# Local attention: the transposes of a tile's first exponents placed ahead of the products with V of the unit before

**Trace summary.** The page is one execution under the profiler, slowest core; times in us unless marked ns, Lnnn a source line. Parts: engine busy times, 40 slices in busy tenths (PEclk is TensorE's granted clock), DMA queues, the critical chain, the costliest instruction groups (busy, mean ns, idle before and its releaser), DMA issues. The chain is left out here.

```text
span 3052.4 us, 52391 instructions
## 1 busy us (share of the span) xinstructions
PE 2902.0 (95%) x18140; PEld 1912.7 (63%) x18141; DVE 1750.9 (57%) x4996; ACT 1471.0 (48%) x4052; POOL 703.6 (23%) x896
## 2 busy tenths in 40 slices
PE   8979999996999997999969999999999999999997
PEld 4547777774656654777746666565666656566664
DVE  5546666664222224777757465673756647475664
ACT  5546666663111113666636456363644636364562
POOL 5511112211000003333213122230322213132221
PEclk9989999997999998999989999999999999999999
DMA  4473323231000002111030111201111020111102
GB/s 131 125 255 81 102 57 105 61 119 34 23 21 24 21 15 59 34 41 42 19 100 20 52 35 32 68 10 49 37 46 54 16 72 10 42 58 52 33 12 75
DMA packets 154213, 170.98 MB, mean 56 GB/s; under 512 B 34081, under 2 KB 142933, under 8 KB 149749
## 3 DMA queue, kind: packets, MB, share of 16 engines
q1 hardware_dynamic: 149173, 149.38, 16.7%
q0 software_dynamic: 4800, 18.49, 1.8%
HBM read 104.72 MB, written 54.71 MB: 52 GB/s over the span
## 5 line engine op out<-in xcount | busy, mean ns | idle before, releaser
L2098 POOL TENSOR_TENSOR s_rn<-s_ssm,s_mhalf 128x16 f32<-128x16 f32 x66 | 191.6, 2903 | 381.8 <-DVE s_ssm L2630 381.8
L2722 DVE CUSTOM_DVE_ANT_0 s_SBE<-s_SC,s_mask,s_rn 128x256 f32<-128x256 f32 (+1 forms) x512 | 208.0, 461 | 119.5 <-ACT s_SBE L2482 81.3
L1688 ACT ACTIVATE s_E<-s_SC,s_mn 128x154 f32<-128x154 f32 x512 | 194.5, 392 | 141.0 <-DVE s_mn L1735 141.0
L1246 PE MATMUL s_A<-gate_up,s_XT 128*128 x560 | 254.7, 598 | 2.9 <-ACT s_XT L1299 2.9
L2482 ACT ACTIVATE s_SBE<-s_SBE,s_nm 128x256 f32<-128x256 f32 (+1 forms) x512 | 247.4, 492 | 16.0 <-DVE s_nm L2722 16.0
L2169 PE MATMUL s_QK<-s_wqkv,s_XTA 128*128 128x512 f32 x528 | 251.6, 605 | 1.5 <-DMA s_wqkv<-in_wqkv 1.5
L943 ACT ACTIVATE s_E<-s_E,s_pm 128x1178 f32<-128x1178 f32 x128 | 162.4, 1270 | 46.3 <-DVE s_pm L1069 46.3
L1305 ACT ACTIVATE s_SG<-s_A 128x512 f32<-128x512 f32 x70 | 41.8, 597 | 296.2 <-PE s_A L1246 296.1
L838 PE MATMUL s_T<-ident,s_E 128*128 128x128 f32 (+1 forms) x1280 | 178.3, 278 | 1.5 <-ACT s_E L943 1.1
L1316 DVE COPY s_HT<-s_T 128x512 f32<-128x512 f32 x70 | 48.4, 692 | 222.8 <-PE s_T L1261 222.8
L2297 PE MATMUL s_QK<-s_HN,s_w 128*128 128x512 f32 x384 | 175.9, 594 | 0.3
(11 more groups left out here) (321 smaller groups left out, 6447.6 us busy)
## 6 DMA issues: line engine op xcount, KB each, us to landing
scratch_regions<-s_zero SPq DMA_DIRECT2D x32, 516.0 KB, 6.0
s_w<-in_w SPq DMA_DIRECT2D x9, 1368.0 KB
s_wqkv<-in_wqkv SPq DMA_DIRECT2D x8, 1536.0 KB, 7.3
s_X<-in_x SPq DMA_DIRECT2D x64, 128.0 KB, 2.7
gate_up<-in_gate_up SPq DMA_DIRECT2D x8, 1024.0 KB, 19.1
scratch_x<-s_X SPq DMA_DIRECT2D x64, 128.0 KB, 2.1
s_wo<-in_wo SPq DMA_DIRECT2D x9, 512.0 KB, 7.4
s_X<-scratch_regions SPq DMA_DIRECT2D x35, 129.0 KB, 2.1
```

Source lines behind the costliest of these rows:

```text
L1246: ins = pe.matmul(A[u % 2][:, n, :], XT[:, s % 2, k, :], GU[:, bass.ds(groups[s], 1), (e * DC + k) * 2 + n, :].rearrange("p a n -> p (a n) ...
L1688: a.activation(E[:, g % 2, k, i * NCTX:(i + 1) * NCTX], SC[g % 2][:, k, i * NCTX:(i + 1) * NCTX], ACT.Exp, scale=-1.0, bias=mn[:, g % 2, 2 ...
L2098: gp.tensor_tensor(rn[:, n % 2, :, :].rearrange("p h a -> p (h a)"), ssm[:], mhalf[:], ALU.pow).then_inc(rn_ready.sem, 1)
L2722: ins = v.tensor_tensor_reduce(SM[:, g % 2, h, skip:], SC[:, h % 2 * 512 + h // 2 * 2 * P + skip:h % 2 * 512 + (h // 2 + 1) * 2 * P], mask ...
```

**Starting point.**

| | before |
|---|---|
| time, median of 3 runs | 3051.93 us (3048.6 to 3052.45) |
| the profiled execution | 3054.24 us, its span 3052.4 us |
| TensorE (PE) busy | 2902.0 us, 95% of the span |
| weight loads (PEld) | 1912.7 us, 63% |
| VectorE (DVE) | 1750.9 us, 57% |
| ScalarE (ACT) | 1471.0 us, 48% |
| mean granted TensorE clock | 0.979 |

**Reference program.**

```python
def local_attention(q, k, v):              # WINDOW = 128, 8 heads of 64
    bq = q.reshape(b, h, w, WINDOW, d) * QK_SCALE
    bk, bv = look_around(bk), look_around(bv)   # own window and the one before
    sim = jnp.einsum('bhwid,bhwjd->bhwij', bq, bk)
    mask = (i < j) | (i > j + WINDOW) | (j == -1)
    sim = jnp.where(mask, -jnp.finfo(sim.dtype).max, sim)
    attn = jax.nn.softmax(sim, axis=-1)
    out = jnp.einsum('bhwij,bhwjd->bhwid', attn, bv)
    return out.reshape(b, h, n, d)
```

**Change tried.** In the loop over tiles, `turn_e(2n)` on TensorE moves from behind `times_v(2n-1)` to in front of it, and on ScalarE `keep_e(2n)` moves in front of `keep_r(2n-1)`. Tile 0 has no products of a unit before, so 7 of the 8 tiles of a pass are concerned. The instructions stay the same.

```diff
@@ TensorE
                         for n in range(N):
                             scores(2 * n + 1)
+                            turn_e(2 * n)
                             if n:
                                 times_v(2 * n - 1)
-                            turn_e(2 * n)
                             if n and n + 2 < N:
                                 query_key(n + 2, 0)
@@ ScalarE
                         for n in range(N):
+                            keep_e(2 * n)
                             if n:
                                 keep_r(2 * n - 1)
-                            keep_e(2 * n)
                             if n + 2 == N:
                                 keep_x(n - 3)
```

**Forecast.** The prediction took TensorE to be the limit in the local layers. Added shape changes of 9.5 us less 2.4 us won gave +7.1 us on 3051.93, so 3059 us, range 3052 to 3064.

**After the run.** Run time stayed within half a per cent, up by 0.18%.

The changed kernel took 3058.32 us (median of 10 runs, 3054.52 to 3060.46), the kernel before 3051.47 us (median of 10). The ratio is 1.0018, 95% interval 1.0010 to 1.0026: about 5.5 us slower by the ratio (3.1 to 7.9); the two medians are 6.85 us apart. The profiled execution took 3058.74 us, with a span of 3056.9 us against 3052.4.

What follows compares the result with a forecast made beforehand.

Steps and rivals of the forecast that it cites:

- The price of a change of shape: TensorE, local layers: one more array shape change per place costs 0.17 us, taken between 0.15 and 0.19.
- The number of places: Reordered places on TensorE: 7 of the 8 tiles in each of 8 layer passes, 56, all counted as paying.
- The gain: Seventh tile: ScalarE empties the exponents' bank earlier, so the turn of the queries wins 0.3 us, 2.4 us in 8 passes.
- The new wait of the transposes for x1: Early transposes wait for x1: no cost, since x1 is done at 1991.36 and the scores end at 1991.88.
- The forecast sum: Whole kernel: 9.5 us of added shape changes less 2.4 us won, +7.1 us.
- The chances: Whole kernel: slower by over 0.2% 0.60, within 0.2% 0.32, faster by over 0.2% 0.08.
- the cost term: TensorE in the local layers: 56 places at 0.17 us for one more shape change each, 9.5 us.
- The way to the other side: Change from transposes to products hidden behind the copies' earlier ends: only the 2.4 us won remains, 3049.5 us.

**Why the prediction was right, and where its terms were off.**

The main cause, shown: in the local attention TensorE is the limit, and the new order makes it change the array's shape four times instead of three between two groups of whole-array work. From a unit's scores to the next whole-array product such a place takes 3.48 us instead of 3.33, because eight transposes take 1.02 us behind the scores and took 0.87 behind other whole-array work. With TensorE's order changed alone in five of the eight tiles, the kernel took 4.3 us more (ratio 1.0014, medians 3054.95 and 3051.01), where four places of 0.15 us in 8 passes give 4.8. With the two transposes of the denominators put ahead of the products instead, and the exponents' transposes left where they were, it took 16 us more (ratio 1.0052), for 14 such places a pass. And with the two put ahead of the products in the changed kernel, where the number of changes of shape stays the same, it took 4.6 us over the kernel before, against 5.5 for the changed kernel, the intervals overlapping almost wholly.

Point by point:

- That TensorE is the limit there, and that the change adds only a change of shape: right. Of the engines' busy times TensorE's alone grew by more than 0.2 us, by 5.6 us of 2902.
- The price of a change of shape was taken as 0.17 us, between 0.15 (two transposes behind products, by the rate of eight) and 0.19 (eight scores passes set beside eight transposes). It measured 0.15, the first: the eight transposes of exponents take 0.87 us behind others of their shape and 1.02 behind scores or products. The second compared two kinds of work, and no run shows scores without a change ahead of them.
- The number of places was taken as 56, 7 tiles in 8 passes; 48 cost something. In the second tile the added 0.15 us is swallowed: there TensorE waited before for VectorE's rotation of queries and keys (the query product behind the reordered pieces took 1.85 us, elsewhere 1.72), and from the tile's scores to the second half of the next queries and keys it is 5.70 us in both traces. So this term was 48 times 0.15, or 7.2 us, and not 9.5.
- The gain, 0.3 us in the seventh tile because the bank comes free earlier, measured 0.26: from the end of the reordered pieces to the feed-forward product that follows the turned queries and keys it was 1.48 us and is 1.22. In 8 passes that is 2.1 us, not 2.4. The wait for the bank did go, but it is not what set the gain: in all 8 passes of both traces that product's weight load starts 0.07 to 0.08 us after ScalarE's copy of its normalized input ends, so the 0.26 us is how much sooner that copy came. The prediction did not name this wait; that its 0.3 came so near is in part luck.
- The new wait of the transposes for x1, the residual sum that is read from their bank, was said to cost nothing: right, x1 is done 0.47 us before the load that needs it.
- The sum by measured terms is 7.2 - 2.1 = 5.1 us; the trace has 5.2 us in eight passes, and the repeated runs 5.5 (3.1 to 7.9). The forecast sum was 7.1. The chances leaned to slower by over 0.2%, and the ratio, 1.0018, lies just inside that bound, with an interval that crosses it. Of the 2.3 us by which the cost term was too large, the eight second tiles make up 1.4 us and the lower price the rest; either alone would have brought the sum under 0.2%.
- The way to the other side, a change of shape hidden behind earlier copies, didn't come: the copies did end earlier, and the place still took 3.48 us.

The prediction did not ask what ScalarE's half does. Put in alone it cost 6 us, by the traces all of it in the last two tiles, where TensorE waited for what ScalarE now copied later; put in only in the five tiles before them it showed no cost (3050.45 against 3051.01). TensorE's half alone cost 17 us. Both together cost 5.5, because each takes the other's waits away. The two halves don't add up, so undoing one of them was no measure of the other; only the runs confined to the second to sixth tiles, where neither half brings a new wait, were.

The Trainium skill, page "TensorEngine Tiling (Array Packing)", section "Tiling Modes", says that a change of tiling mode, unlike a change of tile within one mode, makes TensorE drain. The trace agrees that such a change costs TensorE time: eight transposes take 1.02 us behind scores or products and 0.87 behind work of their own shape. The page gives no price, and that the time is spent as a drain is not shown by any run here.

**What to carry to other kernels.**

Where TensorE is the limit, read its list for the shape of the array as well as for its work: group matmuls of one shape, and price a reordering by the number of changes it adds. In such a trace a change shows as a group that takes longer than the same group elsewhere (1.02 us against 0.87), with idle time of the weight loads ahead of it that has no releaser; the idle time alone is no proof, since it also stood, at 0.24 us, ahead of loads whose shape did not change. When a reordering touches two engines' lists, test each half only where the other engine does not run into a new wait; otherwise the halves' times mislead.

**What was not expected of the hardware.**

The price of a return to the whole array lands on the group that makes it, whatever its work: two transposes take 0.37 us behind products or scores and 0.22 where they stand behind others of the same shape (as in the changed kernel with the two transposes moved), eight take 1.02 instead of 0.87, and the query product 1.91 instead of 1.72, so 0.15 us for the transposes and 0.19 for the query product. The idle time of the weight loads in front of it is no measure of the price: it was 0.33 us behind scores and 0.17 behind products, and the eight transposes took 1.02 us behind either.

What it costs to enter scores or products is not measured apart, since these groups stand behind a change everywhere in this kernel: sixteen records of products take 1.02 us behind scores and behind the whole array alike. An estimate: eight such records take 0.59 us in the second tile, so sixteen at 1.02 leave a fixed part of 0.16 (2 times 0.59 less 1.02), while four and eight transposes behind work of their own shape, at 0.44 and 0.87, leave 0.01. Every run with one more change in a place also had one more return to the whole array, so these runs don't say which of the two to count.
